# A decoder's attended rows taken apart by plain copies instead of being turned

**Profiler page.** One profiled execution on the slowest core, in us unless ns is written; L12 is line 12 of the kernel. 1 busy time (PEld: TensorE's weight loads), 2 busy tenths in 40 slices (PEclk: granted clock), 3 DMA queues, 4 the chain that ended last, 5 costly groups with the idle time before them and its releaser, 6 DMA issues. The chain is left out here.

```text
span 3391.4 us, 74738 instructions
## 1 busy us (share of the span) xinstructions
PE 3182.9 (94%) x29040; PEld 2094.3 (62%) x29040; DVE 2580.7 (76%) x5130; ACT 2165.8 (64%) x3288; POOL 1829.2 (54%) x1676
## 2 busy tenths in 40 slices
PE   5899999999999999999977996999999999999998
PEld 2566666666656666666645563666666666666665
DVE  4677777767767677776667987898888888888867
ACT  3566776767767677676636765665666665666665
POOL 3465665655656556466445533654544444544475
PEclk8899999999999999999988998999999999999999
DMA  4222322232322322222222222000000000000001
GB/s 124 77 64 67 74 78 65 64 67 73 80 70 58 73 70 77 73 63 65 53 63 70 71 72 85 26 27 1 28 1 28 1 28 1 28 14 15 1 14 38
DMA packets 306608, 173.14 MB, mean 51 GB/s; under 512 B 222448, under 2 KB 294384, under 8 KB 304112
## 3 DMA queue, kind: packets, MB, share of 16 engines
q1 hardware_dynamic: 306256, 168.36, 18.6%
HBM read 49.35 MB, written 8.39 MB: 17 GB/s over the span
## 5 line engine op out<-in xcount | busy, mean ns | idle before, releaser
L2842 POOL TENSOR_TENSOR e_hT<-e_h,e_hT 128x512 f16<-128x512 f32 x512 | 612.6, 1198 | 605.8 <-ACT e_hT L2591 582.3
L1217 DVE TENSOR_REDUCE mx<-maxima_pair 128x4 f16<-128x1024 f32 (+1 forms) x384 | 470.0, 1224 | 384.3 <-PE maxima_pair L720 383.8
L2585 ACT ACTIVATE e_h<-e_h,e_b 128x512 f32<-128x512 f32 x512 | 365.4, 714 | 417.2 <-DVE e_h L2671 417.2
L93 PE MATMUL bank<-xT,w_half 128*128 128x512 f16 x2400 | 569.8, 388 | 26.4 <-DMA xT<-xT 24.9
L1330 POOL TENSOR_SCALAR_AFFINE_SELECT PR<-PR 128x512 f32<-128x512 f32 (+1 forms) x384 | 344.8, 906 | 421.4 <-ACT PR L1000 421.4
L1000 ACT ACTIVATE PR<-scores_pair 128x1024 f32<-128x1024 f32 x384 | 392.0, 1021 | 259.4 <-PE scores_pair L732 257.3
L93 PEld LDWEIGHTS bank<-xT,w_half 128*128 128x128 f16 x2400 | 223.4, 99 | 304.6 <-issue 62.7
L2529 PE MATMUL bank<-VS,e_hT 128*128 128x256 f16 x3072 | 391.0, 274 | 5.7 <-DVE VS L2634 4.8
L2529 PE MATMUL bank<-e_w,e_hT 128*128 128x256 f16 x3072 | 388.7, 273 | 4.5 <-POOL e_hT L2842 4.3
L2529 PEld LDWEIGHTS bank<-VS,e_hT 128*128 128x128 f16 x3072 | 301.5, 98 | 113.0 <-DVE VS L2634 5.3
L2529 PEld LDWEIGHTS bank<-e_w,e_hT 128*128 128x128 f16 x3072 | 300.6, 98 | 109.8 <-POOL e_hT L2842 6.5
(11 more groups left out here) (220 smaller groups left out, 6149.6 us busy)
## 6 DMA issues: line engine op xcount, KB each, us to landing
QS<-QK SPq DMA_DIRECT2D x240, 128.0 KB, 2.1
KS<-QK SPq DMA_DIRECT2D x192, 128.0 KB, 2.1
PR<-in_expert_weights SPq DMA_DIRECT2D x16, 1024.0 KB, 4.9
stage<-in_weights SPq DMA_DIRECT2D x48, 256.0 KB, 3.5
xT<-in_x SPq DMA_DIRECT2D x8, 512.0 KB, 3.9
xT_f<-xT SPq DMA_DIRECT2D x8, 512.0 KB, 3.7
stage<-xT_f SPq DMA_DIRECT2D x4, 1024.0 KB, 5.3
out<-stage SPq DMA_DIRECT2D x8, 512.0 KB, 3.5
```

The costliest lines, as they stand in the source:

```text
L93: last = pe.matmul(out, stat(a, k), mov(b, k), start=(k == 0 and n == 0), stop=(k == tiles - 1 and n == 2))
L1217: dve.tensor_reduce(out, src, AX.X, ALU.max, negate=True).then_inc(mx_in.sem, 1)
L2585: act.activation(h32[r % 2][:, j, :], h32[r % 2][:, j, :], ACT.Gelu, bias=b1[:, e, m:m + 1], scale=1.0 / WS)\
L2842: pool.tensor_tensor(hT[r % 2][1][:, f, part], h32[r % 2][:, j, :], hT[r % 2][0][:, f, part], ALU.subtract)\
```

**Timings so far.**

| what | value |
| --- | --- |
| median of 3 runs | 3391.71 us (3389.27 to 3399.71) |
| the profiled execution | 3393.1 us, span 3391.4 us |
| busy over the span | TensorE 3182.9 us (94%), VectorE 2580.7 (76%), ScalarE 2165.8 (64%), GpSimd 1829.2 (54%) |
| decoder on the trace | from the start to about 1,725 us; the last DMA transpose of attended rows starts at 1724.3 us |
| landing of a 128 KB DMA between on-chip buffers (`QS<-QK`) | 2.1 us, median of 240 |

**Task.**

```python
for i in range(L):                                   # L, D, H, F = 4, 256, 16, 1024
    xn = layer_norm(x, ln1_w[i], ln1_b[i])
    x = x + mha(xn, mask, in_proj_w[i], in_proj_b[i], out_proj_w[i], out_proj_b[i])
    xn = layer_norm(x, ln2_w[i], ln2_b[i])
    h = jax.nn.gelu(xn @ ffn1_w[i].T + ffn1_b[i], approximate=False)
    x = x + (h @ ffn2_w[i].T + ffn2_b[i])
...
scores = jnp.einsum('bhqd,bhkd->bhqk', q, k) / math.sqrt(HD)
scores = scores + mask[None]                          # causal, with a slope for each head
attn = jax.nn.softmax(scores, axis=-1)
out = jnp.einsum('bhqk,bhkd->bhqd', attn, v)
out = out.transpose(0, 2, 1, 3).reshape(B, T, D)
return out @ Wo.T + bo
```

**Patch.** The values matrix now has values and ones in alternate columns, so that each chunk of the attention's result has features in even and sums in odd rows. Of each chunk, one DMA copies the sums and one the features to rows of their own (`take_apart`); nothing is turned any more by TensorE or by a DMA transpose on the way to the output projection. The features come out in another order, which the rows of the projection's weights and the value bias follow (`turned`). VectorE inverts the sums of a group in one instruction (`sums_inverted`), two DMA copies join the inverses and repeat them for each feature (`join_sums`, `spread_sums`), and one multiplication divides all rows (`outputs`); the halves go straight into the projection's operands. The queues of all five engines are reordered in the decoder, and the last weights of a layer are split in pieces among other work.

```diff
-    rden = shared["rden"]
-
-    On16 = [OTs[:, 2 + h, :].bitcast(F16).rearrange("p (k t n) -> p k t n", k=KD, t=TT) for h in range(2)]
+
+    sums_at = OTs[:, 2:4, :]
+    rows_at = On[:, :, :].rearrange("p t d -> p (t d)").rearrange("p (k n) -> p k n", k=KD)
+    inverse = sb("inverse", [P, GT], F32)
+    inverse_rows, inverse_split = inverse[0:H, :], inverse[P // 2:P, 0:P]
...
-    OS_ps, rd_in, on_in = sig("OS_ps", TT), sig("rd_in", TT), sig("on_in", TT)
-    oh, ol, oT_in = sig("oh", 1), sig("ol", 1), sig("oT_in", 2, 16)
+    apart = [sig(f"apart{i}", 2 * C // 2, 16) for i in range(2)]
+    divided, spread = sig("divided", 2), sig("spread", 2, 16)
+    oh, ol = sig("oh", 1), sig("ol", 1)
...
-        out = f(("V", 0)) + b(("OS", 0, 1, 2, 3)) + f(("V", 1)) + t(("Y", 0)) + a(("QK", 0, 1)) + f(("MT", 2))
-        out += b(("OP", 0, 1)) + a(("QK", 2)) + t(("Y", 1)) + f(("MT", 3)) + t(("Y", 2)) + a(("QK", 3)) + t(("Y", 3))
+        out = f(("V", 0, 1)) + t(("Y", 0, 1)) + a(("QK", 0, 1)) + f(("MT", 2)) + b(("OP", 0, 1)) + a(("QK", 2))
+        out += t(("Y", 2)) + f(("MT", 3)) + a(("QK", 3)) + t(("Y", 3))
         out += b(("H", 0, 1, 2, 3)) + a(("MT", 0)) + b(("H", 4, 5, 6, 7)) + a(("MT", 1))
         return out + [None] * (-len(out) % R)
...
-        def turn_attended(n):
-
-            sp.wait_ge(OP_ps.sem, OP_ps.after(n - 2))
-            for h, ready in enumerate((oh, ol)):
-                sp.wait_ge(ready.sem, ready.after(n - 1))
-                sp.dma_start_transpose(oT[h].rearrange("p k (t n) -> p (k t) n", t=TT),
-                                       On16[h].rearrange("p k t n -> p (k t n)")).then_inc(oT_in.sem, 16)
+        def take_apart(n, c):
+
+            sp.wait_ge(o_in.sem, o_in.after(n, c + 1))
+            if c == 0:
+                sp.wait_ge(ol.sem, ol.after(n - 1))
+                sp.wait_ge(oh.sem, oh.after(n - 1))
+            sp.dma_start(inverse_split[4 * C * c:4 * C * (c + 1), :], OTs[1:P:P // C, c % 2, :])\
+              .then_inc(apart[c % 2].sem, 16)
+            sp.dma_start(rows_at[P // C * c:P // C * (c + 1), :, :], OTs[0:P:2, c % 2, :]).then_inc(apart[c % 2].sem, 16)
+
+        def join_sums(n):
+
+            sp.wait_ge(divided.sem, divided.after(n, 1))
+            sp.dma_start(inverse_rows, inverse_split).then_inc(spread.sem, 16)
+
+        def spread_sums(n):
+
+            sp.wait_ge(spread.sem, spread.after(n, 1))
+            sp.dma_start(sums_at, inverse_rows.unsqueeze(1).to_broadcast([H, HD, GT])).then_inc(spread.sem, 16)
...
+            if back:
+                join_sums(n - 1)
+            if front:
+                maximum(n, 1)
+            if back:
+                spread_sums(n - 1)
             if ahead:
                 turn_normed(0, n + 1, ((V_ps, n), (QK_ps, n)))
-            if back:
-                turn_attended(n)
             if front:
                 maximum(n, 2)
             if ahead:
                 heads_high(n + 1, 0)
+            if front:
+                take_apart(n, 0)
+            if ahead:
                 heads_low(n + 1, 0)
...
                 maximum(n, 3)
+                take_apart(n, 1)
             if back:
                 turn_normed(1, n - 1, ((H_ps, n - 2),))
             if ahead:
                 heads_high(n + 1, 1)
+                heads_low(n + 1, 1)
+            if front:
+                take_apart(n, 2)
             if swap == 2:
                 raw(l, range(2 * NRAW - 1, 2 * NRAW))
             if ahead:
                 maximum(n + 1, 0)
-                heads_low(n + 1, 1)
-                maximum(n + 1, 1)
+            if front:
+                take_apart(n, 3)
...
                 for k in range(KD):
-                    at = PARTS[part].start * CH + k * wide + m * P
-                    last = pe.matmul(O[:, m:m + 1], w_raw[at // CH % NRAW][:, at % CH:at % CH + P],
+                    step = KD if part == "qkv" and m >= 4 else 1
+                    at = PARTS[part].start * CH + k * wide + (m * P if step == 1 else 4 * P + m - 4)
+                    last = pe.matmul(O[:, m:m + 1], w_raw[at // CH % NRAW][:, at % CH:at % CH + step * (P - 1) + 1:step],
                                      cols[:, l, col + k:col + k + 1], start=k == 0, stop=k == KD - 1)
...
-        def turn_outputs(kind, n, t):
-
-            bank = free_tile(pe, kind, n, "OS", t)
-            if t == 0:
-                pe.wait_ge(o_in.sem, o_in.after(n - 1))
-            for c in range(C):
-                last = pe.transpose(bank[:, c * P:(c + 1) * P], OTs[:, c, t * P:(t + 1) * P], ident[:, :])
-            last.then_inc(OS_ps.sem, 1)
-
         def attended(kind, n, k):
 
-            bank = free_tile(pe, kind, n, "OP", k, ((oT_in, -1),))
+            bank = free_tile(pe, kind, n, "OP", k, ((oh, -1), (ol, -1)))
...
                 key_scores(n, 0, 0)
                 row_scores(n, 2, 0)
                 values(kind, n, 0)
-            if back:
-                turn_outputs(kind, n, 0)
-                turn_outputs(kind, n, 1)
-            if front:
-                key_scores(n, 0, 1)
-            if back:
-                turn_outputs(kind, n, 2)
-                turn_outputs(kind, n, 3)
-            if front:
-                row_scores(n, 2, 1)
                 values(kind, n, 1)
             if swap == 1:
                 norm_bias(n, l, "qkv", 3 * D, 6, COL["ln1b"], nb1_ps)
@@ -833,20 +841,24 @@
                 value_row(n, l)
             if swap == 3:
                 norm_bias(n, l, "f1", F, KF, COL["ln2b"], nb2_ps)
+            if tail:
+                shrunk(kind, n, 0)
+            if front:
+                key_scores(n, 0, 1)
+                row_scores(n, 2, 1)
+            if tail:
+                shrunk(kind, n, 1)
             if front:
                 key_scores(n, 0, 2)
                 row_scores(n, 2, 2)
-            if tail:
-                shrunk(kind, n, 0)
-            if front:
-                row_scores(n, 3, 0)
-                key_scores(n, 1, 0)
             if ahead:
                 if swap == 1:
                     part_ready("qkv", l)
                 queries_keys(kind, n, 0)
                 queries_keys(kind, n, 1)
             if front:
+                row_scores(n, 3, 0)
+                key_scores(n, 1, 0)
                 turn_maxima(kind, n, n, 2)
                 attend(n, 0, swap, l)
                 key_scores(n, 1, 1)
@@ -861,49 +873,49 @@
                 row_scores(n, 3, 2)
             if ahead:
                 queries_keys(kind, n, 2)
+            if front:
+                key_scores(n, 2, 0)
             if tail:
-                shrunk(kind, n, 1)
-            if front:
-                key_scores(n, 2, 0)
+                shrunk(kind, n, 2)
+            if front:
                 turn_maxima(kind, n, n, 3)
                 attend(n, 1)
                 key_scores(n, 2, 1)
-            if tail:
-                shrunk(kind, n, 2)
             if ahead:
                 row_scores(n + 1, 0, 0)
+                queries_keys(kind, n, 3)
             if front:
                 key_scores(n, 2, 2)
-            if ahead:
-                queries_keys(kind, n, 3)
-            if front:
-                key_scores(n, 3, 0)
             if ahead:
                 row_scores(n + 1, 0, 1)
             if tail:
                 shrunk(kind, n, 3)
             if front:
-                key_scores(n, 3, 1)
+                key_scores(n, 3, 0)
             if ahead:
                 row_scores(n + 1, 0, 2)
             if front:
                 attend(n, 2)
-                key_scores(n, 3, 2)
+                key_scores(n, 3, 1)
             if ahead:
                 row_scores(n + 1, 1, 0)
             if back:
                 if swap == 3:
                     part_ready("f1", l)
                 hidden(kind, n, 0)
-                hidden(kind, n, 1)
+            if front:
+                key_scores(n, 3, 2)
             if ahead:
                 row_scores(n + 1, 1, 1)
             if back:
+                hidden(kind, n, 1)
                 hidden(kind, n, 2)
                 hidden(kind, n, 3)
             if ahead:
                 row_scores(n + 1, 1, 2)
                 turn_maxima(kind, n, n + 1, 0)
+            if front:
+                attend(n, 3)
             if back:
                 hidden(kind, n, 4)
                 hidden(kind, n, 5)
@@ -911,8 +923,6 @@
                 hidden(kind, n, 7)
             if ahead:
                 turn_maxima(kind, n, n + 1, 1)
-            if front:
-                attend(n, 3)
             if swap == 3:
...
-        def weights(l, part):
+        def weights(l, part, chunks=slice(None)):
             last = {"qkv": V_ps, "o": OP_ps, "f1": H_ps, "f2": Y_ps}[part]
             act.wait_ge(last.sem, last.after(l * NG - 1))
-            for i in PARTS[part]:
+            for i in PARTS[part][chunks]:
                 act.wait_ge(raw_in[i % NRAW].sem, raw_in[i % NRAW].after(l, i // NRAW + 1))
...
```

(174 more changed lines are left out.)

6 lines of the change are left out of this document (removed).

**Predicted.** The prediction took TensorE to set the pace in the decoder's first 1,700 us. From 3391.7 us it took 78 for the transposes and added 13 for new waits: about 3327 us, range 3298 to 3368.

**Effect.** Slower: a run takes 4.9% more time than it did.

The changed kernel takes 3562.86 us (median of 4 runs, 3553.5 to 3569.66) against 3395.71 us before: slower by the factor 1.0492 (95% interval 1.0459 to 1.0525), 167 us.

What follows compares the result with a forecast made beforehand.

Steps and rivals of the forecast that it cites:

- Step 1: TensorE's queue in the decoder: removing 16 transposes a group saves 2.46 us each group, 78 to 79 us for 32 groups.
- Step 2: Engines and DMA beside TensorE: added work costs only what TensorE then waits; 13 us allowed, under half a microsecond a group.
- Step 3: From last output chunk's copy to next round's output projection: the new chain with two chained transfers is mostly covered.
- The strongest rival: VectorE's multiplication ahead of the maxima: two exposed transfers, about 2.1 us each, cost 134 us against 78; about 3448 us; slower 0.07.
- the 13 us: Allowance for new waits from the rewritten engine queues in the decoder, under half a microsecond a group.

**Why the prediction was wrong.**

**The main cause.** The change took TensorE's 16 transposes of a group away and made VectorE late, and TensorE then waited for VectorE. Two things did most of it. The larger is GpSimd's reordered queue: one of its two additions of a bias row now runs beside the second norm, whose short VectorE instructions (0.16 us alone) take 0.65 us there, and the maxima that TensorE needs stand behind them. With GpSimd's queue alone in its old order the kernel took 3452.8 us, 110 us less than the 3562.9 of the changed one. The smaller is the 512 KB transfer that repeats the inverted sums, 7.5 us to landing: cut to 32 KB alone, which leaves most of the division out, it gave 53 us back. With both edits the kernel took 3402.8 us, 160 of the 167 us less.

VectorE's short norm instructions took 371 us in the decoder against 166 before. GpSimd's old order brought them to 282 only, because the first norm still ran beside GpSimd's low halves of hidden tiles (1.08 us an instruction). With these halves and the additions cut to 8 columns, and no instruction moved, they took 167 us and the kernel 3431.2 us.

The Trainium skill, page "SBUF — State Buffer", section "Who interferes with whom", says that a VectorE instruction with two SBUF inputs contends with a GpSimd instruction that reads SBUF, and that the one issued first keeps the shared pair for its whole length. The trace agrees: the squares and slopes, with two inputs each, went from 0.16 us to the length of one GpSimd addition (0.65 to 0.67 us), while the aggregation with one input kept its 156 ns, also at 1070.4 us, beside GpSimd's additions.

**Step 1, the transposes come off TensorE and their time comes back almost one for one: the first half was right.** They were forecast at 78 to 79 us for 32 groups, and TensorE's 512 transposes, 75 us of busy time, are gone. VectorE's own division also got no dearer, 2.17 us a group against 2.7. But TensorE's busy time fell by only 29 us, from 3182.9 to 3153.5: what was left took longer. The 3,072 matmuls of the second FFN product alone took 391.0 us against 363.3, and where 24 of them took 4.46 us instead of 2.79, the granted clock was 0.61 instead of 1.00.

**Step 2, work added beside TensorE costs only what TensorE then waits, and the reordered queues 13 us: the rule was right, the term was the miss.** TensorE's idle time between 500 and 900 us rose from 12.5 to 51.2 us. A usual round grew from 50.3 to 57.3 us, where 2.4 us less had been expected: nearly 9.5 us of waits and slower clock in place of under half a microsecond. On average over the rounds it was less, 51.7 to 56.3 us. Over the whole run TensorE stood still for 404 us against 209. The forecast took VectorE's instruction times from the old trace, as if they were its own; they depended on what GpSimd did in the same microseconds. In the old order both additions waited for the second norm, so the two never met there. The change's edit to GpSimd's queue, not among the lines printed ahead, moves one addition ahead of that wait, and no term priced it.

**Step 3, the chain of transfers is mostly covered: wrong in size and in effect.** Where the prediction priced the two transfers, it took the 2.1 us of a 128 KB copy for each. The first, 32 KB, took 2.0 us; the second, 512 KB, took 7.5. VectorE waited 46 us for it in 29 rounds, with the maxima behind it in its queue, and the transposes of the normalised rows were issued behind it. The strongest rival had named this path, an exposed chain ahead of the maxima, at 134 us against 78. It happened, yet was worth 53 us alone and was not the larger cause. With GpSimd's old order in place it was worth 50 us. With two low halves of hidden tiles moved back in VectorE's queue as well, it was worth 96: VectorE then came to the division earlier and waited longer for the transfer (65.4 us against 39.7 between 100 and 1650 us).

**Within the 13 us too: VectorE's own order.** The allowance for rewritten queues also had to cover this. Two of VectorE's tasks had moved into the next round, the low halves of the last two hidden tiles. Moving them back was worth 21 us once the two causes were undone. With the long transfer still there it gave nothing, and the time rose from 3452.8 to 3477.5 us. One more wait belongs to VectorE's order: when the decoder drains, TensorE waits 15.9 us for the last group's low halves. Ahead of them in VectorE's queue stand the reciprocal, for which VectorE itself waits 15.95 us until the last sums arrive, and the first norm of the next block. Before, no such wait was there. Moving the two halves back did not change it, 15.9 us again, and the reciprocal was not moved by itself.

**Where the expected gain is.** With GpSimd's order and the two halves back and the transfer cut, the kernel took 3381.5 us, 0.42% faster than before, and a usual round 49.97 us, only 0.4 us less. TensorE's busy time was now 65 us less than before (3117.6 us), but it stood still for 55 us longer, 15.9 of them in the drain. In such a round TensorE still waits 0.76 and 0.59 us for ScalarE's tiles, 0.51 for VectorE's maxima, 0.22 for a transfer and 0.21 for the hidden tiles: 2.3 us, against 0.5 in such a round before. So most of the 2.4 us that the transposes had cost went into new waits. What is left as changed is the rest of the new order of TensorE's, ScalarE's and VectorE's queues and of the data path; none of it was undone alone, and whether the old order would set the gain free stays open. So does why the first norm now runs beside GpSimd's hidden tiles (short instructions of 1.08 us each): VectorE's maxima that used to stand ahead of it were moved behind, but that was not tried by itself. Three of the 32 rounds, those that load a layer's last weights, got shorter, from 62.6 to 63.0 us before to 58.8 to 59.8 after. Cutting these weights in pieces is the likely reason, not tried by itself.

**What to carry to other kernels.**

An engine's instruction times in a trace hold for the neighbours it had there: when a change moves GpSimd's work, look at which VectorE instructions run in the same microseconds, above all chains of short ones, and price each at the length of the GpSimd instruction beside it. Work taken off the busiest engine counts only once every queue that feeds it has that much slack; add up the chain that leads to its next wait, with the landing time of a transfer of the same size and form. Size alone would not have done: 512 KB transfers in the trace before landed in 3.5 to 4.9 us, the one that repeats 16 partitions in 7.5. Undo causes together as well as alone: here the same move of two instructions cost 25 us with the long transfer and gave 21 without it.

**What the runs showed of the hardware that was not expected.**

- VectorE's 128x4 instructions took 0.16 us alone and 0.54 to 1.16 us beside GpSimd. The length follows GpSimd's instruction (0.65 us beside additions of 0.70 us, 1.08 beside low halves of 1.16 us), not their own. The integer halving and first guess, which read one tensor, were held as well (the first guess 859 ns on average, 170 before). GpSimd gained: its 128x1024 cast fell from 3094 to 1100 ns on average, as VectorE no longer ran its hidden tiles beside it.
- A DMA from 16 partitions repeated to 512 KB landed in 7.5 us, one of 32 KB from the same tile in 2.0 us, and a 128 KB copy in 2.1 us.
- A reciprocal of 64x128 values took 0.95 us, a 128x1024 multiplication 1.22 us: some six times as much for each value of a partition.
